# A perceiver block with routed experts: order of TensorE's work within a tile, the bias fold at the start, the scatter of the routing list, and the rounding of the number of expert blocks

## The diff under test

Five things, all in one diff.

1. Within a tile of the loop TensorE does the product with ctx in one piece (it was cut in two), then the small scores, the next tile's transposes, and the logits; ScalarE takes its copies in the same order.
2. At the start the bias columns come by DMA; VectorE multiplies and adds the rows of Wk and Wq by them, and TensorE sums over partitions with one product with ones for each bias, in place of two sets of transposes and eight products. The first tile's work is written out between the weight products.
3. The 64 list scatters go straight from `addr` and `entry`, without copies and the waits for them.
4. Experts without rows get no block; a table of the experts that have rows (16 more steps of VectorE) gives the order in which weights are loaded.
5. With n blocks needed, 4*floor((n-1)/4)+4 blocks ran; now 4*floor((n-2)/4)+5 run.

```diff
     NB = (NROW * K + E * (P - 1)) // P
-    NB += NB % 2
+    NB += 5
...
# SyncE
+            sp.dma_start(bias_cols[:], bqkv[0:2].rearrange("n (c p) -> p n c", p=P), allow_slow_non_contiguous=True).then_inc(bias_cols_loaded, 16)
             sp.wait_ge(mask_rows_ready, 1)
             sp.dma_start(mask_dram, mask_rows).then_inc(mask_stored, 16)
+            load_ctxT(0)
             sp.dma_start(bias_sb[:]...).then_inc(bias_loaded, 16)
-            load_ctxT(0)
...
-            load_expert(0)
-            load_expert(1)
-            with sp.Fori(0, NT // 2 - 1) as k:
+            for t in range(4):
+                sp_shared(t, t % 2, True)
+            sp.wait_ge(finals_step, F_TABLE)
+            load_expert(0)
+            load_expert(1)
+            with sp.Fori(2, NT // 2 - 1) as k:
                 for q in range(2):
                     sp_shared(2 * k + q, q, True)
-            for q in range(2):
-                sp.wait_ge((listed0, listed1)[q], 16 * K * (NT // 2))
+            sp.wait_ge(listed, 16 * K * NT)
             sp.dma_start(list_sb[:], list_dram.rearrange("(p b) w -> p b w", p=P)).then_inc(list_loaded, 16)
...
# GpSimd
-            list_copy(0, 0, False)
-            pool.wait_ge(entries_copied, 2)
-            list_copy(1, 1, False)
-            list_scatter(0, 0)
-            with pool.Fori(1, NT // 2) as k:
-                for q in range(2):
-                    t = 2 * k - 1 + q
-                    pool.wait_ge(entries_copied, 2 * t + 2)
-                    list_copy(t + 1, q, True)
-                    list_scatter(t, 1 - q)
-            pool.wait_ge(entries_copied, 2 * NT)
-            list_scatter(NT - 1, 1)
+            for t in range(NT):
                 for r in range(K):
+                    pool.indirect_dma_start(out=list_dram, out_offset=bass.IndirectOffsetOnAxis(ap=addr[:, t, r:r + 1], axis=0),
+                                            in_=entry[:, t, r, :], in_offset=None).then_inc(listed, 16)
...
# ScalarE, act_iter: exp_neg (of the logits) goes from ahead of the copy of xT1 to behind the exp of prob2
...
# VectorE
+            def weighted_rows(n, rows):
+                dve.wait_ge(bias_cols_loaded, 16)
+                out = weighted[n][:].rearrange("p c n -> p (c n)")
+                dve.tensor_scalar(out, rows[:, 0], bias_cols[:, n, 0:1], None, ALU.mult).then_inc(weighted_step, 1)
+                for ec in range(1, DC):
+                    dve.wait_ge(weighted_step, DC * n + ec)
+                    dve.scalar_tensor_tensor(out=out, in0=rows[:, ec], scalar=bias_cols[:, n, ec:ec + 1], in1=out, op0=ALU.mult, op1=ALU.add).then_inc(weighted_step, 1)
...
-                step(dve.tensor_scalar(nblk[:], nblk[:], 1.0, None, ALU.max))
...
             def finals_experts():
+                step(dve.tensor_scalar(present[:], nblk[:], 0.0, None, ALU.is_gt))
+                step(dve.tensor_scalar(end_seen[:], present[:], -2.0 * NB, 2.0 * NB, ALU.mult, ALU.add))
+                step(tt(end_seen[:], end_seen[:], end_blk[:], ALU.add))
+                step(dve.tensor_reduce(out=n_present[:], in_=present[:], axis=AX.X, op=ALU.add))
+                step(dve.tensor_scalar(last_present[:], n_present[:], -1.0, None, ALU.add))
+                step(dve.tensor_scalar(two_before[:], n_present[:], -3.0, None, ALU.add))
...
+            def finals_order():
+                step(tt(nb_cmp[:], lower[:], present[:].unsqueeze(1).to_broadcast([P, E, E]), ALU.mult))
+                step(dve.tensor_reduce(out=compact[:], in_=nb_cmp[:], axis=AX.X, op=ALU.add))
+                step(tt(nb_cmp[:], compact[:].unsqueeze(1).to_broadcast([P, E, E]), iota_b[:, 0:E].unsqueeze(2).to_broadcast([P, E, E]), ALU.is_equal))
+                step(tt(present_id[:], present[:], iota_b[:, 0:E], ALU.mult))
+                step(tt(nb_cmp[:], nb_cmp[:], present_id[:].unsqueeze(1).to_broadcast([P, E, E]), ALU.mult))
+                step(dve.tensor_reduce(out=order_f[:], in_=nb_cmp[:], axis=AX.X, op=ALU.add))
+                step(dve.tensor_copy(order_i[:], order_f[:]))
+                step(dve.tensor_scalar(past_last[:], n_present[:], 1.0, None, ALU.add))
+                step(dve.tensor_scalar(splits_f[:], iota_b[:, 0:E], past_last[:], None, ALU.min))
+                step(dve.tensor_scalar(splits_i[:], splits_f[:], -1.0, float(CH), ALU.add, ALU.mult))
...
-                step(dve.tensor_scalar(more_f[:], end_blk[:, E - 1:E], -1.0 - SURE * XG, None, ALU.add))
+                step(dve.tensor_scalar(more_f[:], end_blk[:, E - 1:E], -2.0 - SURE * XG, None, ALU.add))
...
# TensorE, pe_iter
                 if A:
                     pe.wait_ge(p1T_ready, i + 1)
                     pe.wait_ge(ctx_loaded, 16 * (i + 1))
-                    pv(range(KC // 2))
-                if C:
-                    pe.wait_ge(xT3_ready, i - 1)
-                    ... the logits
-                if nxt:
-                    ... transposes(psB, xn1, DC, xT1_done)
+                    pv(range(KC)).then_inc(O1_done, 1)
                 if B:
                     pe.wait_ge(xT2f_ready, j + 1)
                     pe.wait_ge(qT_ready, j + 1)
                     ... the small scores, S2_done
-                if A:
-                    pv(range(KC // 2, KC)).then_inc(O1_done, 1)
+                if nxt:
+                    pe.wait_ge(xn1_ready, i + 2)
+                    transposes(psB, xn1, DC, xT1_done)
+                if C:
+                    pe.wait_ge(xT3_ready, i - 1)
+                    if B:
+                        pe.wait_ge(s2_ready, j + 1)
+                    ... the logits, logits_done
...
-            def folded_bias(n, ps, cols, rows_of):
-                for ec in range(DC):
-                    last = pe.matmul(ps[:], cols[:, ec], rows_of[:, ec], start=(ec == 0), stop=(ec == DC - 1))
-                last.then_inc(folded_done, 1)
+            def folded_bias(n, ps):
+                pe.wait_ge(weighted_step, DC * (n + 1))
+                pe.matmul(ps[:], ones[:], weighted[n][:].rearrange("p c n -> p (c n)"), start=True, stop=True).then_inc(folded_done, 1)

             pe.wait_ge(ident_ready, 1)
-            weight_transposes(wq_loaded, 0, wq_banks, False)
             pe.wait_ge(xn1_ready, 1)
             transposes(psB, xn1, DC, xT1_done)
+            weight_transposes(wq_loaded, 0, wq_banks, False)
             weight_transposes(wk_loaded, 1, wk_banks, True)
-            pe.wait_ge(bias_loaded, 16)
-            for n in range(2):
-                pe.wait_ge(wq_rows_ready, 2 + n)
-                transposes(bias_banks[n], bias_sb[:, n], DC, wT_done)
...
             qk_product(2)
-            pe.wait_ge(bias_cols_ready, 1)
+            pe.wait_ge(qk_lo_ready, 2)
+            pe.wait_ge(p1_ready, 1)
+            transposes(psA, prob1, KC, p1T_done)
             qk_product(3)
-            pe.wait_ge(bias_cols_ready, 2)
-            folded_bias(0, psO2, bq_cols, wk_rows)
-            pe.wait_ge(qk_lo_ready, 1)
-            folded_bias(1, psS2, bk_cols, wq_rows)
-            pe.wait_ge(qk_lo_ready, 2)
-            pe_iter(0, True, False, False, True)
+            pe.wait_ge(p1T_ready, 1)
+            pe.wait_ge(ctx_loaded, 16)
+            pv(range(KC)).then_inc(O1_done, 1)
+            pe.wait_ge(xn1_ready, 2)
+            transposes(psB, xn1, DC, xT1_done)
+            pe.wait_ge(route_consts, 3)
+            folded_bias(0, psO2)
+            folded_bias(1, psS2)
+            pe.wait_ge(ctxT_loaded, 32)
+            pe.wait_ge(xT1_ready, 2)
+            scores(1, range(DC - 1))
+            pe.wait_ge(xn2_ready, 1)
+            transposes(psB, xn2, DC, xT2_done)
+            scores(1, range(DC - 1, DC)).then_inc(S1_done, 1)
             pe_iter(1, True, True, False, True)
...
# the last blocks: two were written out behind the groups of 4, now three are
             b = XG * last + XG - 2
-            pe_block(b, XG - 2, e, expert_of(b - 1), more=False)
-            final = expert_of(b + 1)
-            pe_block(b + 1, XG - 1, final, e, more=False)
+            pe_block(b, XG - 2, e, expert_of(b - 1))
+            after = expert_of(b + 1)
+            pe_block(b + 1, XG - 1, after, e, more=False)
+            final = expert_of(b + 2)
+            pe_block(b + 2, XG, final, after, more=False)
```

More of the change, by code:

```diff
@@ L162, in perceiver_block @@
         spare_col = sb("spare_col", [P, 1], stack=phase1)
-        bq_cols, bk_cols = qT, xT2f
+        bias_cols = sb("bias_cols", [P, 2, DC], stack=phase1)
+        weighted = (qT, xT2f)
         mask_raw, mask_rows = mask_bias[0:B, :].bitcast(I32), xg_junk[0:B, 0:TK]
@@ L179, in perceiver_block @@
         wk_banks = [psA, psO, psS, psQ]
-        bias_banks = [psR, psO2]
         qk_banks = [psS2, psA, psQ, psR]
@@ L213, in perceiver_block @@
         end_blk = sb("end_blk", [P, E])
+        present = sb("present", [P, E])
+        end_seen = sb("end_seen", [P, E])
+        n_present = sb("n_present", [P, 1])
+        last_present = sb("last_present", [P, 1])
```

(151 more changed lines are left out.)

## The program it belongs to

```python
# x (32, 64, 512), ctx (32, 512, 512), mask (32, 512), all float32
def xattn(query, key, value, mask):                      # per batch row
    scores = einsum('bqd,bkd->bqk', query, key) / sqrt(512)
    scores = where(mask == 0, -inf, scores)
    return einsum('bqk,bkd->bqd', softmax(scores), value)

def attn(x, Wq, bq, Wk, bk, Wv, bv):                     # one head of 512, 64 positions
    q, k, v = x @ Wq.T + bq, x @ Wk.T + bk, x @ Wv.T + bv
    return softmax(causal(q @ k.T) / sqrt(512)) @ v

def ffn(h):                                              # 2048 rows, 16 experts
    scores = sigmoid(h @ router_weight.T)
    sc = scores + e_bias
    # 4 groups of 4 experts: the 2 groups with the largest sum of their top two stay;
    # of the experts in them the top 4 by sc are taken
    tw = scores of the 4, divided by their sum, times 2.5
    routed = sum over the 4 of tw * (silu(h @ gate[e].T) * (h @ up[e].T)) @ down[e].T   # inner size 256
    shared = (silu(h @ sh_gate.T) * (h @ sh_up.T)) @ sh_down.T                          # inner size 512
    return routed + shared

x = x + xattn(layernorm(x), ctx, ctx, mask)
x = x + attn(layernorm(x), ...)
x = x + ffn(layernorm(x))
```

## Where the time went without the edit

| | before |
|---|---|
| time, median of 3 runs | 932.27 us (930.99 to 936.49) |
| the profiled execution | 935.41 us, span of the trace 933.7 us |
| TensorE busy | 856.8 us, 92% of the span |
| VectorE, ScalarE, GpSimd busy | 47%, 39%, 37% |
| mean granted TensorE clock | 0.975 |
| share of the chain that ended last | PE 66%, DMA 11%, issue 7%, POOL 6%, DVE 5%, ACT 3% |
| gathers of routed blocks (xg), and scatters to out | 76 each |
| scatters to list_dram | 64 |

### Profiler output for the unedited kernel

One profiled execution on the slowest core, in us unless ns is written; L12 is line 12 of the kernel. 1 busy time (PEld: TensorE's weight loads), 2 busy tenths in 40 slices (PEclk: granted clock), 3 DMA queues, 4 the chain that ended last, 5 costly groups with the idle time before them and its releaser, 6 DMA issues.

```text
span 933.7 us, 16763 instructions
## 1 busy us (share of the span) xinstructions
PE 856.8 (92%) x4076; PEld 619.9 (66%) x4077; DVE 436.2 (47%) x1147; ACT 362.7 (39%) x786; POOL 344.3 (37%) x478
## 2 busy tenths in 40 slices
PE   5999999999999977789999499999999999999983
PEld 4346555655556556568888378878787787877762
DVE  2254555655565565763335243453266334442350
ACT  3234433443344343112223243553376335543441
POOL 1000000000000000065566436666566755655542
PEclk9999999999999988989999799999999999999998
DMA  9487767786787624112121646786579855875543
GB/s 330 170 298 296 290 245 279 298 297 249 268 300 296 241 77 168 46 46 62 51 68 35 228 128 124 174 233 115 106 199 272 178 104 102 236 178 100 104 58 44
DMA packets 42294, 165.57 MB, mean 177 GB/s; under 512 B 7904, under 2 KB 8160, under 8 KB 35488
## 3 DMA queue, kind: packets, MB, share of 16 engines
q1 hardware_dynamic: 23200, 125.39, 37.1%
q0 software_dynamic: 19072, 39.93, 22.6%
HBM read 132.05 MB, written 33.24 MB: 177 GB/s over the span
## 4 chain that ended last, share of the span: by engine, by line
PE 66%; DMA 11%; issue 7%; POOL 6%; DVE 5%; ACT 3%; DVEq 1%; POOLq 0%; ACTq 0%; SPq 0%
PE psQ L1569 10%; PE psR L1569 10%; PE psO L1569 9%; PE psS L1434 6%; PE psO L1441 6%; PE psR L1427 5%; POOL list_dram L601 5%; PE psQ L1427 4%; DMA list_dram<-entry_st,addr_st 4%; PE psA L1415 4%; DMA out_dram<-acc,idxs 3%; PE psB L1415 2%; PE psS L1487 2%; PE psO L1503 2%; PE psB L1583 2%
## 5 line engine op out<-in xcount | busy, mean ns | idle before, releaser
L1569 PE MATMUL psQ<-wts,xh 128*128 (+1 forms) x432 | 143.9, 415 | 17.1 <-issue 8.2
L547 POOL TENSOR_TENSOR rstd<-veps,minus_half 128x1 f32<-128x1 f32 x48 | 26.3, 549 | 325.4 <-DVE veps L956 325.4
L1569 PE MATMUL psR<-wts,xh 128*128 (+1 forms) x432 | 140.6, 407 | 3.5 <-DVE wts L1379 1.9
L629 POOL DMA_INDIRECT out_dram<-acc,idxs x76 | 123.1, 1619 | 38.7 <-POOL idxg L622 21.6
L1569 PE MATMUL psO<-wts,h_hi_T 128*128 (+1 forms) x432 | 133.7, 391 | 2.5 <-DVE h_lo_T L1081 2.5
L1081 DVE TENSOR_TENSOR h_lo_T<-psB,h_hi_T 128x256 fp32r<-128x256 f32 x108 | 45.7, 423 | 127.8 <-ACT h_hi_T L822 127.8
L1569 PEld LDWEIGHTS psQ<-wts,xh 128*128 128x128 f32 x432 | 80.5, 196 | 36.4 <-issue 20.9
L1569 PEld LDWEIGHTS psO<-wts,h_hi_T 128*128 128x128 f32 x432 | 81.2, 188 | 19.8 <-issue 1.8
L1569 PEld LDWEIGHTS psR<-wts,xh 128*128 128x128 f32 x432 | 78.3, 191 | 19.7 <-issue 5.6
L1569 PE MATMUL psQ<-wts,xl 128*128 (+1 forms) x216 | 86.9, 402 | 0.0
L1569 PE MATMUL psR<-wts,xl 128*128 (+1 forms) x216 | 85.4, 395 | 0.0
(11 more groups left out here) (240 smaller groups left out, 1397.1 us busy)
## 6 DMA issues: line engine op xcount, KB each, us to landing
ctxT_sb<-in_ctxT_dram SPq DMA_DIRECT2D x16, 2048.0 KB, 8.4
ctx_sb<-in_ctx_dram SPq DMA_DIRECT2D x16, 2048.0 KB, 7.7
raw<-in_ew_dram SPq DMA_DIRECT2D x16, 1536.0 KB, 7.1
acc<-in_x_dram SPq DMA_DIRECT2D x16, 256.0 KB, 8.3
mask_bias<-mask_dram SPq DMA_DIRECT2D x32, 128.0 KB, 2.9
xn_dram<-xn SPq DMA_DIRECT2D x16, 256.0 KB, 6.3
xT_dram<-xT SPq DMA_DIRECT2D x16, 256.0 KB, 2.4
xraw<-xT_dram SPq DMA_DIRECT2D x16, 256.0 KB, 2.8
```

Source lines behind the costliest of these rows:

```text
L629: pool.indirect_dma_start(out=out, out_offset=bass.IndirectOffsetOnAxis(ap=idxs[g][:, 0:1], axis=0), in_=y_rows[:, g], in_offset=None, com ...
L1569: ins = pe.matmul(ps[:], a[:, c], w(c), start=first and k == 0, stop=last and k == 3 * chunks - 1)
```

## On the chip

Change in run time: -1.6%.

| | before | after |
|---|---|---|
| time, median | 933.16 us (4 runs, 930.99 to 936.49) | 918.83 us (4 runs, 917.41 to 919.51) |
| ratio | | 0.984, 95% interval 0.981 to 0.987 |
| span of the profiled execution | 933.7 us | 915.7 us |
| routed blocks | 76 | 73 |

The change makes the kernel 14 us faster, where 31 us were forecast.

The account below looks back on a forecast made before the run. The prediction took TensorE to bound nearly the whole kernel and summed five places: 932.3 - 7 (start) - 2 (loop) + 4 (tables) - 7 (border) - 19 (routed blocks) = 901 us, range 884 to 919 us.

Parts of the forecast that it names:

- The shared stage: Third shared tile: sixteen more small VectorE table steps, about 0.3 us each, ahead of what TensorE needs; 4 us more.
- the routed blocks: Routed blocks: 73 likeliest needed, so the new rounding runs 73 in place of 76; three fewer give 19 us less.
- the two prices that the forecast went between: Routed blocks, price of one block: 4.77 us of TensorE, or some 6.7 us between the last scatters.
- The start: Kernel start: cheaper bias folds, 3.43 to about 0.86 us each, and first tile's ctx product moved; 7 us less.
- The order within a tile: Loop over tiles: a little earlier xn and a little wait for the second softmax; 2 us less in all.
- The border: Between shared and routed work: scatters end some 30 us earlier, the last acc store still holds ScalarE; 7 us less.
- The rival: Whole kernel: 77 blocks, no gain from the acc store, slower tiles and table steps give 944 us; slower by over 1%: 0.03.

Follow-up runs that it names:

- run 77: Not a run's label but a count of routed blocks: changed kernel with every expert given at least one block again runs 77; 937.76 us in one run.

## Review

### Why the gain was half of what was forecast

The measured outcome, 14 us faster (933.2 to 918.8 us), is mainly the sum of a start that is 8.3 us shorter, three routed blocks fewer (15.2 us) and a border 6.3 us shorter, less 12.7 us that the shared stage got longer; these parts are read from two profiled executions, whose spans are 18.0 us apart. The main cause of the miss is in those 12.7 us: 9.1 us of them were lost where SyncE issues two expert loads. That was in the diff, and the forecast had no term for it; this is the step that failed. The shared stage (4 us forecast, 12.7 us measured) and the routed blocks (19 us forecast, 15.2 us measured) make up 12.5 us of the 12.9 us by which the sum was too good; the errors of the other terms are 1.3 us or less each and nearly cancel.

- **The failed step: the shared stage was priced at 4 us for the tables alone.** The tables were sized about right: the tile in which VectorE works them out was 4.7 us longer, and TensorE's wait in it went from 3.0 to 7.8 us. But the order of experts is now known only behind the tables, so the loads of the first two experts moved from ahead of the shared tiles to between tiles 3 and 4. SyncE issued the first at 411.49 us, then waited 6.2 us for it to land, and issued the second; a tile's input, due at about 411 us (VectorE was done with its buffer at 410.8 us), was issued at 419.59 us behind that second load and took 6.59 us, where the median is 2.7 us. TensorE waited 6.9 us, and its granted clock from 409 to 437 us was 0.88 of full speed. With these loads put back ahead of the shared tiles the kernel took 910.35 us, 8.5 us less; with only the second moved two tiles later, 906.88 us in one run, 12 us less. The second is the better cure, as the loads had cost about 2 us in their old place too: from the first to the second stored tile it took 11.8 us in the kernel before and 12.7 us with the loads put back, against 10.2 us in the changed kernel and with the split loads. The Trainium skill, "DMA: Bandwidth & Descriptors", section "Queues, rings and completion order", says that each DMA engine consumes descriptors in ring order; the trace agrees, with the 6.59 us of the input behind 1.5 MB. The section "Anatomy of one DMA — SWDGE (gpsimd) path" of the same page of the Trainium skill says that DMA engines do not wait on semaphores, and that such a wait happens on the sequencer that issues; the trace agrees, here for SyncE, with its wait of 6.2 us.
- **The forecast that three blocks fewer would run: right in the number, in part by another road.** The forecast took 73 as the likeliest number of blocks needed before, so that the rounding alone would do. With a block given to each expert 77 run, so 74 or more were needed before. In the stage of routed blocks VectorE splits 56 pieces of experts' weights before and 52 after, four to an expert: one expert has no rows, and leaving out its block brings the count from 74 to 73. The rounding without it would have run 77. The forecast's 19 us was too much: four blocks put back cost 20.4 us in one run, 5.1 us each, so three are about 15 us, and the stage gained 15.2 us, the dearer loop exit below included. Of the two prices that the forecast went between, the 6.7 us between scatters fits only some of the last ones (6.3, 6.9, 6.4 and 4.9 us); from the first to the last scatter the mean distance is 5.1 us in both kernels.
- **A cost in that stage that the forecast left out.** The room for blocks grew from 80 to 84, and three rounds of TensorE's run-time loop are skipped behind the last group, where it was one. TensorE waited 4.24 us at the exit, where it had waited 1.93 us, and then ran a few products at a granted clock of 0.50, the lower level of 1.2 GHz (1.16 us a pair in place of 0.72 us). With room for 76 blocks, and one round skipped, the wait was 2.58 us, slow products still followed, and the stretch was 1.4 us shorter; the time was 913.64 us, 5.2 us less, and what made up the rest of that stays open.
- **The start: right.** 7 us were forecast, 8.3 us came. The folds went from 3.43 us to 1.02 us each, and the first tile's product moved between the weight products.
- **The order within a tile: right in kind, small.** 2 us were forecast for the loop, 1.0 us came: 18.74 us a tile in place of 18.80 us. TensorE hardly waited in the loop before, so there was hardly anything to take.
- **The border: right.** Copies and waits gone, the last piece of the list was scattered at 471.2 us in place of 515.4 us, ahead of the end of the shared stage; the 8.62 us in which TensorE waited for gathered rows went. The last store of acc, behind an expert's load, then set the end as forecast, so 6.3 us came back and not more; 7 us were forecast.
- **The rival (a slower kernel, with 77 blocks run)** did not come to be; with the empty expert's block put back 77 blocks did run, and the kernel took 937.76 us in one run.

### What to carry to other kernels

When a table decides which data is loaded, find out where the load lands in its queue's program: a wait for one load to land holds back every small transfer that is issued behind it, and those may feed the bound engine. Price each instruction that a diff moves, also on the engine that does no arithmetic. Where work is rounded up in groups, count what runs, blocks and skipped rounds both, from the run-time number and not only from the average.

### What the runs showed of the hardware beyond that

- Skipped rounds of a run-time loop are not free: three of them ahead of TensorE's last blocks left 4.24 us of idle time; with two it was 2.76 us and with one 2.58 us, and both of these ended with VectorE's split of the gathered rows. A granted clock of about 0.5 followed for a few products behind all three waits; behind the 1.93 us of the kernel before none did.
- An input of 256 KB that took 2.7 us in the median took 6.59 us behind a load of 1.5 MB in the same queue. Where it was issued in time, 6.9 us behind such a load made TensorE wait for nothing (the kernel with the second load moved two tiles later); where its issue had also waited, TensorE waited 6.9 us.
